# Value groups with four neighbouring tokens in a partition: matmuls over every fourth column, stores in runs of 2 KB

## The chip, the cores and the metric

The kernel runs as one program on all 8 cores of one Trainium2 chip. The metric is the device time in microseconds of the slowest core, from one execution to the next. Engines are named as the profile names them: PE is the matrix engine and PEld its weight loads, DVE the vector engine, ACT the scalar engine, POOL GpSimd, SP the engine that issues most DMAs (its rows read SPq).

## The reference

Two images of 128 channels and 64x64 pixels go through group norm, a hybrid layer (layer norm, 7x7 neighbourhood attention with 4 heads, projection, a small MLP with two more norms, residuals), and then, as tokens, through a causal linear attention and a top-2-of-8 mixture of experts. The change touches one array of the first layer: the values of the neighbourhood attention.

```python
x = x.transpose(0, 2, 3, 1)
y = _ln(x, g1, be1)
qkv = (x @ qkv_w.T + qkv_b).reshape(Bb, Hh, Ww, 3, HEADS, DH).transpose(3, 0, 4, 1, 2, 5)
q = qkv[0] * DH ** (-0.5)
kt, vt = (qkv[1], qkv[2])
Kw = kt[:, :, ih, iw, :]
Vw = vt[:, :, ih, iw, :]
attn = softmax(einsum('bnhwd,bnhwijd->bnhwij', q, Kw) + rpb[:, bih, biw])
out = jnp.einsum('bnhwij,bnhwijd->bnhwd', attn, Vw)
```

## The kernel before

Four cores share an image; each of them computes the whole first layer of its image and then its own share of the second. The program is a row of blocks that all engines leave together: an opening block (lines 452 to 830), the attention block (872 to 1157), the rest of the first layer, and the second layer. Inside a block each engine runs its own list of instructions, written by hand, and waits on semaphores.

**Y** (line 283) holds the normalised image with its channels on the 128 partitions and 72 rows of 70 tokens of float32 along them (64x64 pixels with a border). In the opening block a loop over `k` makes it band by band (8 image rows, 512 tokens). On PE (lines 817 to 830), for each `k`: `turn_y(k)` transposes four tiles of the normalised band into a bank, ACT copies it into Y (`store_y`), and then PE makes what hangs on the band before: `keys(k-1)`, one matmul with 512 moving columns, and `values` for each group of `groups_of(k-1)`.

**Values.** The 5040 tokens of `Yflat` are 45 slices of 112 (`CHK`). A group is four slices, 448 tokens (`VG`), so there are 12 groups, the last with one slice. `values` (line 355) makes a group: for each slice a matmul whose stationary operand (the one loaded by LDWEIGHTS) is the slice of Y, 128 partitions by 112 columns, and whose moving operand is the 128x128 weight `WV`. The result, 112 tokens by 128 channels, goes to the n-th quarter of a PSUM bank. A float32 matmul appears in the trace as two passes, each a LDWEIGHTS and a MATMUL, so a group is 8 of each. `store_v` (ACT, line 361) copies the bank to SBUF, 112x512. `values_out` (SP, line 365) writes it to the DRAM array `values` in the order of tokens; it waits for `v_stored` and, through the four semaphores `v_out`, for the store of four groups before. Groups 0 to 8 are made in the opening block and stand in `vtok`; the last three are made in the attention block at steps 1, 3 and 5 (`LATE_V`, line 855) in the bank `QP` and stand in `vlate`.

**Who reads the values.** In the attention block SP issues 72 loads (`load_values`, line 302), one for a chunk of 8 rows and a strip of 14 columns: 112 tokens, 512 bytes to a partition. After 20 of them come the stores of the last three groups. `weigh` (PE, line 1090) waits for a strip's loads (`v_in`) and multiplies attention weights by the values. POOL (line 906), DVE (line 973) and ACT (line 1034) wait near the start of the attention block for the stores of groups 0 to 8 (`earlier_out`), since later buffers take the place of `vtok`.

Of the kernel before, what the change touches and what calls it, by code (L numbers as in the profile page):

```python
# [37 lines left out]
CHK = BROWS * KC  # L38
# [24 lines left out]
def wait(eng, sem, value):  # L63

    if value > 0:
        eng.wait_ge(sem, value)


def build(nc, x, xt, kept, prep, rows, rpb, laT, expw, rw, rb, expb, own, out):
    ctx = ExitStack()  # L70
    with ctx:
        def sb(stack, name, shape, dt=F32):
            return stack.enter_context(nc.sbuf_tensor(name, shape, dt))
# [213 lines left out]
        WV = sb(attn_mem, "WV", [P, P])  # L287
# [31 lines left out]
        tile = lambda t: slice(t * P, (t + 1) * P)  # L319
# [18 lines left out]
        slices = lambda i: range(VG * i, min(VG * (i + 1), SLICES))  # L338
# [3 lines left out]
        flat = vdram.rearrange("r c n -> (r c) n")  # L342
        Yflat = Y[:].rearrange("p r c -> p (r c)")
# [10 lines left out]

        def values(pe, bank, i):

            for n, j in enumerate(slices(i)):
                ins = nc.tensor.matmul(bank[0:CHK, tile(n)], Yflat[:, j * CHK:(j + 1) * CHK], WV[:], start=True, stop=True)  # L358
            ins.then_inc(v_made, 1)

        def store_v(act, bank, i, dst):
# [3 lines left out]
        def values_out(sp, i, src):  # L365

            sp.wait_ge(v_stored, i + 1)
            wait(sp, v_out[i % VBUFS], 16 * (i // VBUFS))
            sp.dma_start(flat[slices(i)[0] * CHK:(slices(i)[-1] + 1) * CHK, :].rearrange("(g p) n -> p g n", p=CHK),
                         src).then_inc(v_out[i % VBUFS], 16)  # L370

        def shift_x(m):
# [4 lines left out]
        with ExitStack() as mem:  # L377
# [77 lines left out]
            def _(sp):  # L455
# [29 lines left out]
                for i in range(groups_of(NBLK - 1)[0]):  # L485
                    values_out(sp, i, vtok[:, i])
# [277 lines left out]
            def _(pe):  # L764
# [52 lines left out]
                for k in range(NBLK):  # L817
                    turn_y(k)
                    if k == NBLK - 3:
                        pe.wait_ge(rows_done, 2)  # L820
                        queries(pe, PREP[0], 0)
                    if k:
                        wait(pe, y_stored, k)
                        wait(pe, k_stored, k - 2)
                        keys(pe, KP[(k - 1) % 2], k - 1)
                        for i in groups_of(k - 1):
                            pe.wait_ge(wide_ready, 3)
                            wait(pe, v_stored, i - 1)
                            values(pe, VP[i % 2], i)
# [4 lines left out]
        with ExitStack() as mem:  # L834
# [39 lines left out]
            @block.sync  # L874
            def _(sp):
                for n, (ch, s) in enumerate(value_loads):
                    if n == OUT_AT:
                        for i in groups_of(NBLK - 1):
                            values_out(sp, i, late_values(i))
                    load_values(sp, ch, s)  # L880

                sp.dma_start(LW[:], laT).then_inc(late_in, 16)
                sp.dma_start(EW[:], expw).then_inc(late_in, 16)
                sp.dma_start(RW[:], rw).then_inc(late_in, 16)
                sp.dma_start(v_bias[:], rows[:, ROWS.index("lbv"), :].broadcast_to([P, P])).then_inc(late_in, 16)
                sp.dma_start(RB[:], rb.broadcast_to([P, NE])).then_inc(late_in, 16)
                sp.wait_ge(late_set, EBX_ZERO)
                for t in range(T):
                    sp.dma_start(EBX[t * NE:(t + 1) * NE, t, :], expb).then_inc(late_in, 16)
# [167 lines left out]
            def _(pe):  # L1057
# [56 lines left out]
                for g in range(PAIRS):  # L1114
# [4 lines left out]
                    if m == 0 and s in LATE_V:  # L1119

                        pe.wait_ge(k_stored, NBLK)
                        pe.wait_ge(v_stored, LATE_V[s])
                        values(pe, QP, LATE_V[s])
# [45 lines left out]
        tile = lambda t: slice(t * P, (t + 1) * P)  # L1169
# [694 lines left out]
```

## Time and profile before

| | |
|---|---|
| median of 3 runs | 273.72 us (272.44 to 280.46) |
| the profiled execution, its own time | 274.83 us |
| span of its slowest core, core 7 | 273.0 us, mean granted clock 0.976 |
| spans of the other cores | 269.4 to 272.7 us |
| busy over the span: PE, DVE, ACT, POOL | 84%, 71%, 64%, 56% |
| opening block on core 7 | about 0 to 56.2 us |
| attention block on core 7 | about 56.5 to 166 us |
| DMA | 18867 packets, 16.44 MB; 17158 of the packets under 2 KB |

The profile is one execution. A row of the timeline is a start, a length and a group of like instructions; the length of a group of matmuls reaches from the first one's start to the last one's end. The ends of matmuls are modelled: one pass of 128 columns is shown as 272 ns, but the next starts 0.109 us later. So the pace is read from starts. Idle time before an instruction stands in square brackets with what released it.

### The profile page before, as it was taken

The numbers are of one execution on the slowest core, as the hardware profiler recorded it, in microseconds if no ns is written. First come the engines' busy times: TensorE is split into PE (matmuls) and PEld (weight loads), VectorE is DVE, ScalarE is ACT, GpSimd is POOL, SyncE is SP. The second block draws the span as 40 slices with busy tenths as digits, with TensorE's granted clock in tenths as the row PEclk, the third lists the DMA queues.
The fourth block names the chain that finished last, engine by engine and source line by source line (L and its number), as shares of the span: only waits on it lengthen the run. The fifth ranks groups of instructions, "written<-read, shape, count | busy, mean of one in ns | idle before, by whom it ended". The sixth has DMA issues, their size and how long they took to land. (4 is left out here: it accounts for less than half of the span.)

```text
span 273.0 us, 9118 instructions; the slowest of 8 cores (269.4 to 273.0 us)
## 1 busy us (share of the span) xinstructions
PE 228.5 (84%) x3186; PEld 168.7 (62%) x3186; DVE 192.8 (71%) x1010; ACT 174.7 (64%) x523; POOL 152.8 (56%) x208
## 2 busy tenths in 40 slices
PE   0266598978999999899998888949998887999994
PEld 0264385726686868586867675829887764854341
DVE  0779988245677878878888675885878734766984
ACT  1021288949997978778799945846886555253643
POOL 4264794039667888878797862584544530021453
PEclk9999999999999999999999999997999997999988
DMA  6994135442333322410000000000000000000002
GB/s 141 286 326 140 45 129 174 134 123 74 107 104 87 86 81 76 151 31 4 2 6 4 4 2 0 2 1 1 2 0 4 0 0 0 2 1 0 1 0 78
DMA packets 18867, 16.44 MB, mean 60 GB/s; under 512 B 2869, under 2 KB 17158, under 8 KB 18822
## 3 DMA queue, kind: packets, MB, share of 16 engines
q1 hardware_dynamic: 18688, 15.86, 19.9%
q8 instruction: 25, 0.41, 0.6%
q14 instruction: 20, 0.16, 0.2%
q10 hardware_dynamic: 134, 0.02, 0.1%
HBM read 11.66 MB, written 4.20 MB: 58 GB/s over the span
## 5 line engine op out<-in xcount | busy, mean ns | idle before, releaser
L1020 ACT ACTIVATE E<-S,smin 128x140 f32<-128x140 f32 x128 | 51.1, 404 | 4.4 <-DVE smin L956 3.7
L912 POOL TENSOR_TENSOR FR<-E,erec 128x280 f32<-128x280 f32 x64 | 41.5, 654 | 17.6 <-DVE erec L965 17.1
L169 POOL TENSOR_TENSOR rs<-ve,halfneg 128x4 f32<-128x4 f32 x32 | 33.0, 1030 | 29.9 <-DVE ve L161 29.7
L1087 PE MATMUL PP<-keep,FR 128*112 128x128 f32 (+2 forms) x256 | 36.2, 278 | 3.9 <-DVE PT L945 2.2
L956 DVE CUSTOM_DVE_ANT_0 S<-SP,tab 128x140 f32<-128x140 f32 x128 | 33.0, 295 | 8.1 <-PE SP L1073 7.6
L945 ACT ACTIVATE PT<-PP 112x512 f32<-112x512 f32 x48 | 28.3, 590 | 14.8 <-PE PP L1087 14.8
L1087 PEld LDWEIGHTS PP<-keep,FR 128*112 128x112 f32 (+2 forms) x256 | 26.7, 127 | 12.8 <-issue 6.8
L1073 PE MATMUL SP<-KEY,Q 32*32 32x140 f32 x1024 | 23.4, 288 | 2.5 <-PEq L377 1.2
L1020 ACT ACTIVATION_READ_ACCUMULATOR E<-S,smin 128x1 f32 x128 | 24.5, 192 | 0.0
L1073 PEld LDWEIGHTS SP<-KEY,Q 32*32 32x32 f32 x1024 | 14.0, 103 | 13.1 <-issue 10.8
L965 DVE RECIPROCAL erec<-esum 128x2 f32<-128x2 f32 x64 | 10.2, 160 | 13.0 <-ACT E L1020 12.3
L1102 PE MATMUL OP<-PT,V 112*32 112x64 f32 x1024 | 17.6, 220 | 1.3 <-issue 1.3
L1102 PEld LDWEIGHTS OP<-PT,V 112*32 112x32 f32 x1024 | 15.1, 110 | 4.2 <-issue 4.0
L554 POOL TENSOR_TENSOR trs<-tve,halfneg 128x4 f32<-128x4 f32 x8 | 8.4, 1048 | 10.8 <-DVE tve L722 10.8
L1471 POOL TENSOR_TENSOR half<-prod 128x256 f32<-128x256 f32 x8 | 5.8, 730 | 15.0 <-ACT prod L1509 15.0
L1465 POOL TENSOR_TENSOR rs<-ve,halfneg 128x4 f32<-128x4 f32 x2 | 2.0, 1008 | 21.1 <-DVE ve L1585 21.1
L237 ACT ACTIVATE att<-rT,nb,rs 128x128 f32<-128x128 f32 x32 | 13.7, 484 | 0.0
L358 PEld LDWEIGHTS VP<-WV,Y 128*112 128x112 f32 x72 | 9.7, 191 | 4.1 <-issue 4.0
L158 DVE BATCH_NORM_AGGREGATE mvs<-bn 128x2 f32<-128x6 f32 x128 | 11.8, 153 | 0.2 <-issue 0.2
L279 DVE SCALAR_TENSOR_TENSOR xT<-Z,rs,xT 128x128 f32<-128x128 f32 x28 | 7.9, 344 | 5.2 <-PE Z L184 3.4
L631 DVE BATCH_NORM_STATS2 stat<-att 128x6 f32<-128x512 f32 x8 | 5.1, 685 | 8.7 <-DMA att<-in_x 8.7
L945 DVE COPY PT<-PP 112x512 f32<-112x512 f32 x16 | 10.9, 684 | 0.4 <-PE PP L1087 0.4
(321 smaller groups left out, 602.6 us busy)
## 6 DMA issues: line engine op xcount, KB each, us to landing
V<-values SPq DMA_DIRECT2D x72, 56.0 KB
att<-in_x SPq DMA_DIRECT2D x4, 512.0 KB, 8.9
xT<-in_xt SPq DMA_DIRECT2D x4, 512.0 KB, 13.3
values<-vtok SPq DMA_DIRECT2D x9, 224.0 KB, 3.0
tab<-bias_table SPq DMA_DIRECT2D x8, 210.0 KB
bias_table<-far SPq DMA_DIRECT2D x3, 210.0 KB
EW<-in_expw SPq DMA_DIRECT2D x1, 512.0 KB
out<-oT SPq DMA_DIRECT2D x4, 128.0 KB, 1.8
```

Of the source, the lines that this page charges most:

```text
L158: inc(nc.vector.bn_aggr(mvs[k][:, d, t, :], bn[k][:, d, t, :]), f"mv{k}")
L169: inc(nc.gpsimd.tensor_tensor(rs[k][:, m, :], ve[k][:, m % 2, :], halfneg[:], ALU.pow), f"rs{k}")
L237: inc(nc.scalar.activation(xn[:, m % 2, tile(t)], rT[:, m, tile(t)], ACT.Identity, bias=nb[3][:, m, t:t + 1], scale=rs[3][:, m, t:t + 1]), ...
L358: ins = nc.tensor.matmul(bank[0:CHK, tile(n)], Yflat[:, j * CHK:(j + 1) * CHK], WV[:], start=True, stop=True)
L912: nc.gpsimd.tensor_tensor(frames[:, g % DEEP], E[:, g % DEEP], erec[:, g % DEEP, :].unsqueeze(2).broadcast_to([P, 2, NK]), ALU.mult).then_ ...
L945: ins = nc.scalar.activation(dst, src, ACT.Copy) if on_act(g) else nc.vector.tensor_copy(dst, src)
L956: nc.vector.tensor_tensor_reduce(S[:, g % DEEP, t, :], SP[h][:, t * NK:(t + 1) * NK], tab[:, g // HEADS % 2, row_class(m, t), h, :], 1.0, ...
L965: nc.vector.reciprocal(erec[:, g % DEEP, :], esum[:, g % DEEP, :]).then_inc(rec_done, 1)
L1020: nc.scalar.activation(E[:, g % DEEP, t, :], S[:, g % DEEP, t, :], ACT.Exp, bias=smin[:, g % DEEP, t:t + 1], scale=-1.0, accum_out=esum[:, ...
L1073: ins = mm(SP[h][j * NQ:(j + 1) * NQ, t * NK:(t + 1) * NK], Q[hs, m % 2, 2 * s + t, :], KEY[hs, r0:r0 + KR, s * QC:s * QC + KC], start=Tru ...
L1087: ins = nc.tensor.transpose(PP[g % 2][0:keys_in, at:at + P], FR[:, g % DEEP, begin:begin + keys_in], ident)
L1102: ins = mm(OP[hs, 2 * NQ * s:2 * NQ * (s + 1)], V[:, m + c, s, hs], PT[:, (HEADS * n + h) % PTS, c, :, j * NQ:(j + 1) * NQ], start=c == 0, ...
```

## The change

Two places change. `values` takes the same 448 tokens as before, but the g-th matmul now takes tokens g, g+4, g+8 and so on of the group: its stationary operand is still 128 partitions by 112 columns, at every fourth float32 of Y. The partition p of the bank, of `vtok` and of `vlate` then holds tokens 4p to 4p+3, which are neighbours in DRAM, and `values_out` writes them as one run of 2 KB for a partition where it wrote four runs of 512 bytes. The last group has one slice and stays as it was. The array in DRAM is the same, byte for byte, and so are its loads. The order of instructions on every engine, their number and their waits are the same; of the stores the form changes.

```diff
         def values(pe, bank, i):
 
-            for n, j in enumerate(slices(i)):
-                ins = nc.tensor.matmul(bank[0:CHK, tile(n)], Yflat[:, j * CHK:(j + 1) * CHK], WV[:], start=True, stop=True)
+            tokens, n = slices(i), len(slices(i))
+            group = Yflat[:, tokens[0] * CHK:(tokens[-1] + 1) * CHK].rearrange("p (k g) -> p g k", g=n)
+            for g in range(n):
+                ins = nc.tensor.matmul(bank[0:CHK, tile(g)], group[:, g, :], WV[:], start=True, stop=True)
             ins.then_inc(v_made, 1)
@@
             sp.wait_ge(v_stored, i + 1)
             wait(sp, v_out[i % VBUFS], 16 * (i // VBUFS))
-            sp.dma_start(flat[slices(i)[0] * CHK:(slices(i)[-1] + 1) * CHK, :].rearrange("(g p) n -> p g n", p=CHK),
+            sp.dma_start(flat[slices(i)[0] * CHK:(slices(i)[-1] + 1) * CHK, :].rearrange("(p g) n -> p g n", p=CHK),
                          src).then_inc(v_out[i % VBUFS], 16)
```

## Rows read from the trace of the kernel before

**Rows 1.** Busy time in a stretch: us; PE, PEld, DVE, ACT, POOL; clock; DMA share, GB/s.

```profile
49.00:54.50 5.50, 5.50 (x38) 4.29 (x37) 0.80 (x2) 5.30 (x11) 0.00 (x0) 1.00 0.51 141
```

**Rows 2.** Timeline of PE, opening block: start, length, instructions, [idle before, releaser].

```profile
35.10 1.91 PE L358 MATMUL VP<-WV,Y 128*112 128x128 f32 x8
...
38.41 1.91 PE L358 MATMUL VP<-WV,Y 128*112 128x128 f32 x16
...
41.48 1.03 PE L358 MATMUL VP<-WV,Y 128*112 128x128 f32 x8
42.71 0.63 PE L814 MATMUL TB<-keep,yn 128*128 128x128 f32 x4 [0.20 <-issue]
...
44.05 1.03 PE L358 MATMUL VP<-WV,Y 128*112 128x128 f32 x8
45.73 0.63 PE L814 MATMUL TB<-keep,yn 128*128 128x128 f32 x4 [0.64 <-DVE yn L733]
...
48.05 1.03 PE L358 MATMUL VP<-WV,Y 128*112 128x128 f32 x8
48.92 0.60 PE L814 MATMUL TB<-keep,yn 128*128 128x128 f32 x4
...
50.24 1.91 PE L358 MATMUL VP<-WV,Y 128*112 128x128 f32 x16
52.15 0.63 PE L814 MATMUL TB<-keep,yn 128*128 128x128 f32 x4
...
53.49 1.03 PE L358 MATMUL VP<-WV,Y 128*112 128x128 f32 x8
```

**Rows 3.** Timeline of ACT in the opening block, two of the value copies.

```profile
40.36 0.60 ACT L363 ACTIVATE vtok<-VP 112x512 f32<-112x512 f32 x1 [0.20 <-PE VP L358]
...
55.25 0.58 ACT L363 ACTIVATE vtok<-VP 112x512 f32<-112x512 f32 x1
```

**Rows 4.** Value stores, line 369: issue ns min/median/max, first and last start; landing.

```profile
L369 SPq DMA_DIRECT2D values<-vtok x9: 305/317/2583, 37.7 to 55.9; - x9
...
DMA to landing us min/median/max: 2.6/2.9/12.1
```

**Rows 5.** What SP waited for: us in total, times, longest.

```profile
SPq L66 <- DMA values<-vtok: 6.3, 3, 5.7
```

**Rows 6.** Passes of the value matmuls: ns min/median/max, first and last start, shapes.

```profile
L358 PEld LDWEIGHTS VP<-WV,Y x72: 173/177/306, 34.3 to 54.1; 128*112 128x112 f32 x72
L358 PE MATMUL VP<-WV,Y x72: 270/272/417, 35.1 to 54.3; 128*112 128x128 f32 x72
```

**Rows 7.** Passes of four other lines, with moving operands of other patterns.

```profile
L254 PE MATMUL Z<-att,W x14: 592/594/595, 168.5 to 209.6; 128*128 128x512 f32 x14
...
L347 PE MATMUL KP<-Y,WK x14: 599/601/1057, 33.4 to 53.1; 128*128 128x512 f32 x14
...
L327 PE MATMUL QP<-Y,WQ x14: 650/654/757, 57.8 to 136.8; 128*128 128x512 f32 x14
...
L1073 PE MATMUL SP<-KEY,Q x1024: 275/282/311, 56.6 to 150.8; 32*32 32x140 f32 x171
```

**Rows 8.** Timeline of PE in the second layer: eight passes of eight moving columns.

```profile
244.58 1.04 PE L1752 MATMUL G<-RW,tdT 128*128 128x8 f32 x8
```

**Rows 9.** The page's DMA queue of stores and loads: packets, MB, share of 16 engines.

```profile
q1 hardware_dynamic: 18688, 15.86, 19.9%
```

**Rows 10.** Timeline of DVE: the eighth and last score before its wait at line 973.

```profile
61.20 0.30 DVE L956 CUSTOM_DVE_ANT_0 S<-SP,tab 128x140 f32<-128x140 f32 x1
```

**Rows 11.** Timeline of ACT at the attention block's start.

```profile
65.31 0.58 ACT L363 ACTIVATE vlate<-QP 112x512 f32<-112x512 f32 x1
...
68.32 0.59 ACT L363 ACTIVATE vlate<-QP 112x512 f32<-112x512 f32 x1
```

**Rows 12.** Timeline of PE at the same place.

```profile
63.23 1.03 PE L358 MATMUL QP<-WV,Y 128*112 128x128 f32 x8
...
66.98 1.04 PE L358 MATMUL QP<-WV,Y 128*112 128x128 f32 x8
```

## The prediction

> **What bounds the kernel now.** I read the page first, then the busy time by stretch. The change works in the opening block (to 56.2 us) and in the first 20 us of the attention block, so those are what matter. At the end of the opening block PE is busy for all of 49.0 to 54.5 us and ACT for 5.30 of 5.50, DVE and POOL for almost nothing [rows 1]: PE and ACT, which hand bands to each other, set when the block ends. The timeline of PE then shows where it ever waits between 35.1 and 54.5 us: only twice in earnest, before the transposes at 42.71 and at 45.73 [rows 2]. ACT in turn waits for value matmuls at 40.36 [rows 3]. The block closes with ACT's copy of the ninth group at 55.25, ending at 55.83, and SP's issue of its store, 0.305 us [rows 3, 4]. All engines leave the block together and nothing later waits for a fixed moment, so what this block gains or loses the kernel gains or loses.
>
> **The stores.** Eleven stores (nine and two; the one-slice group stays) change from 448 packets of 512 bytes to 112 of 2 KB: 3696 packets fewer of 18688. The queue's packets take 19.9% of 16 engines over 273 us [rows 9], 869 us of one engine, 46.5 ns each; so at most 172 us of one engine, 10.7 us of all sixteen, are saved, less whatever larger packets take longer. Who would notice? A store lands 2.9 us after its issue at the median, 12.1 at most [rows 4]. SP waits 6.3 us for earlier value stores [rows 5], but the store it then issues last, at 55.86, follows ACT's copy directly and no wait of SP's. The first to wait for all nine is DVE, behind its scores, which end at 61.50 [rows 10]; ACT and POOL wait later. The last store, issued at 55.86, should land near 58.8, so 2.7 us of cover hide any gain. If that cover were gone, a landing 1 us sooner would be worth at most that 1 us. The loads of values are as before in form, number and order, and wait for stores of the first groups, long landed. What of a store stands on the path is the issue of the last one, 0.305 us [rows 4]: bounds are -0.3 (free) and +0.35 (twice as dear). I take 0, since the same engine writes as many bytes from as many partitions.
>
> **The weight loads.** 88 of the 90 passes (72 in the opening block, 16 of 18 in the attention block) now load 112 columns that lie four float32 apart. No row shows a stationary operand with a step, so I bound it by moving operands. 128 moving columns are shown as 272 ns [rows 6] and 512 in one run as 594 [rows 7]: (594-272)/384 = 0.84 ns a column, and 112 columns read in 94 ns. Keys read Y in 8 runs of 64 columns: 601 ns, 7 more. Queries read it in 64 runs of 8: 654 ns, 60 more [rows 7]. That is 0.9 ns for each run. Scores read 10 runs of 14 columns: 282 ns at the median [rows 7], where one run of 140 would be 272+12x0.84 = 282; there a jump costs nothing. So the lower bound for a step of four is nothing, the upper 0.94 ns (60/64) for each of 112 elements, 105 ns, a load of 199 ns of reading. I take the upper one: every element is then alone, and runs of 8, which pay, are nearer to that than runs of 14.
>
> The Trainium skill ("SBUF — State Buffer", the note on SBUF cachelines) says that SBUF is read in lines of 16 bytes, that reads need at least two hits on a line to run at full rate, and that each read crossing to a new line pays. Y's rows begin 12 bytes past a multiple of 8, so each run of 8 has a line that it hits once, as does each run of 64; by that rule 112 lone elements all pay, and the sum is the one below; by the runs of 14 alone it would be zero. It speaks against this change.
>
> **What a slower load costs.** Eight passes with 128 moving columns behind loads of 112 take 1.03 us [rows 2]; eight with only 8 moving columns behind loads of 128 take 1.04 [rows 8]. So the pace is that of the longer of the two reads, with about 5 ns on top: now (1.03-0.27)/7 = 0.109 us a pass, afterwards 0.199+0.005 = 0.204. That is 0.095 us more for each pass except the first of a bunch, whose load is pulled ahead under the matmul before. The seven bunches in the opening block are 8, 16, 8, 8, 8, 16 and 8 passes [rows 2]. A bunch of 8 grows by 7x0.095 = 0.67, one of 16 by 15x0.095 = 1.4 us. The first runs at half pace (1.91 us for 8 passes); at half pace the loss might double, or the clock come up under it, so I give it 1.0. Sum on PE: 1.0 + 1.4 + 0.67 + 0.67 + 0.67 + 1.4 + 0.67 = 6.5 us.
>
> What of it reaches the end? Before the transposes at 42.71 PE has come to 1.0+1.4+0.67 = 3.1 us late. Its own work used to reach 42.35 (41.48 and 8 passes of 0.109), so 0.36 us are slack: 2.7 late. Next it used to reach 44.92 and wait to 45.73, for bands that come through ACT; but ACT's copy at 40.36 had itself waited for a value group [rows 3] and now comes 2.4 later, and with it that band: 45.73+2.4 = 48.1, against 44.92+2.7+0.67 = 48.3 for PE's own. 2.6 late. From there: +0.67 at 48.05 and +1.4 at 50.24 make 4.7, less 0.16 of idle before 52.15: 4.5, and +0.67 for the ninth group: 5.2. PE's last value pass used to end at 54.52, ACT's copy of it to begin at 55.25 [rows 2, 3], so 0.7 us are covered: **the opening block ends 4.5 us later**. If ACT had no such cover it would be 5.2.
>
> In the attention block two bunches grow by 0.67. The first used to end at 64.26, its copy to start at 65.31; it is covered. The second ended at 68.02, its copy began at 68.32 [rows 11, 12]: 0.4 is left, and some of it is taken up where ACT sets the pace. I take +0.3.
>
> **Sum.** 0 for stores, +4.5, +0.3: +4.8 us. Against its own time the profiled execution would go from 274.83 (span 273.0 and 1.8 around it) to 279.6. That execution is 1.1 us above the median of the runs shown, 273.72, so I predict 278.5 us, 1.8% more.
>
> **Rivals.**
> - *A strided load costs nothing.* For it: runs of 14 are free, the load has a reading port of its own by the way it overlaps, and 0.84 ns a column may leave time for a fresh line each time. Against: the queries' 60 ns. Then nothing on a path changes but the last issue: 273.7, between 273.2 and 274.3. Chance 0.28.
> - *Slower by over 2%: a lone element costs more than in the queries, or load and matmul no longer overlap.* In the queries each lone element stands between two runs, which can hide part of its price; here 112 follow each other. If a pass cost load plus matmul, 0.199+0.107 = 0.306 us, each would lose 0.197, the block about (0.197/0.095) x 6.5 = 13.5 less 2 of slack and cover, and the attention block 1: +12, so 286. It goes past 2% as soon as the loss of a pass is over about 0.105 us, against the 0.095 taken. Full form: chance 0.07.
> - *The stores were what holds something back.* For it: 12.1 us of landing and SP's 5.7 us wait. Against: nobody but SP waits, and SP has caught up by the last store. Worth up to 1 us in landings and 0.3 in issue, 272.5. Chance 0.04.
>
> **How the numbers follow.** The forecast has the rest, 0.61, and its own range is 276.5 to 280.5, from 0.065 to 0.13 us a pass. About 2% is what a measurement of this kernel can tell from no change, 5.5 us. In the forecast a bit over a quarter lies above it, 0.17, with the second rival 0.24. Faster by over 2% needs 5.5 us from stores that hide behind 2.7 us of cover: 0.03. Within 2%: 0.73. The range goes from the middle of the first rival to the forecast's upper end: 273.2 to 281.
>
> **What the next profile would show.** Right: LDWEIGHTS of the value line at some 280 ns for 177, bunches of 8 at about 1.7 us for 1.03 and of 16 at about 3.3, ACT waiting longer for VP, the opening block ending near 60.7, keys and queries unchanged. The load at 177 ns and bunches of 1.03 make the first rival. DMA packets should fall to about 15170, a store's issue tell what its form costs, and SP's wait for stores shrink with no engine behind it gaining. The prediction is wrong in its walk if the bunches grow and the block's end does not follow, and wrong in its premise if the attention block, after its first 15 us, changes its length.

## The result, and the profile after

| | before | changed |
|---|---|---|
| median, first measurement | 273.31 us | 279.18 us |
| ratio, first measurement | | 1.0209, interval 1.0137 to 1.0281 |
| ratio, measured a second time | | 1.0170, interval 1.0126 to 1.0214 |
| ratio, a third time | | 1.0139, interval 1.0086 to 1.0192 |
| profiled execution, span of the slowest core | 274.83, 273.0 us | 279.87, 277.9 us |

The change makes the kernel slower, by 1.4 to 2.1%, that is by 3.8 to 5.7 us. The prediction said 278.5 us, +4.8. The ratios leave out executions in which the cores of one die show a lower granted clock and the time is some per cent longer; each median of the first measurement contains one such execution of four, and the trace of `stores_only` below is one (cores 2 and 3 at 0.935 and 0.960).

The page of the changed kernel (slowest core: core 3): packets, the queue of stores and loads, and the two passes of the value matmuls, which are now line 360 (busy us, mean ns of one):

```profile
DMA packets 15171, 16.44 MB, mean 59 GB/s; under 512 B 2869, under 2 KB 12230, under 8 KB 15126
...
q1 hardware_dynamic: 14992, 15.86, 18.8%
...
L360 PEld LDWEIGHTS VP<-WV,Y 128*112 128x112 f32 x72 | 16.0, 300 | 3.8 <-issue 3.8
...
L360 PE MATMUL VP<-WV,Y 128*112 128x128 f32 x72 | 15.5, 367 | 0.0
```

The 3696 packets are gone, and the queue's share fell from 19.9% [rows 9] to 18.8%. The weight loads are what changed on an engine: 300 ns in the mean. Line 360 alone, by duration (min/median/max), shows 303 where [rows 6] had 177:

```profile
L360 PEld LDWEIGHTS VP<-WV,Y x72: 278/303/311, 35.5 to 60.0; 128*112 128x112 f32 x72
L360 PE MATMUL VP<-WV,Y x72: 270/370/421, 36.3 to 60.1; 128*112 128x128 f32 x72
```

For the walk through the opening block take core 7, as in [rows 2]. Timeline of PE on core 7 of the changed kernel:

```profile
35.01 1.76 PE L360 MATMUL VP<-WV,Y 128*112 128x128 f32 x8
...
37.92 3.36 PE L360 MATMUL VP<-WV,Y 128*112 128x128 f32 x16
...
42.44 1.72 PE L360 MATMUL VP<-WV,Y 128*112 128x128 f32 x8
43.99 0.60 PE L816 MATMUL TB<-keep,yn 128*128 128x128 f32 x4
...
45.31 1.71 PE L360 MATMUL VP<-WV,Y 128*112 128x128 f32 x8
46.86 0.60 PE L816 MATMUL TB<-keep,yn 128*128 128x128 f32 x4
...
49.15 1.71 PE L360 MATMUL VP<-WV,Y 128*112 128x128 f32 x8
50.70 0.60 PE L816 MATMUL TB<-keep,yn 128*128 128x128 f32 x4
...
52.02 3.37 PE L360 MATMUL VP<-WV,Y 128*112 128x128 f32 x16
55.22 0.60 PE L816 MATMUL TB<-keep,yn 128*128 128x128 f32 x4
...
56.54 1.71 PE L360 MATMUL VP<-WV,Y 128*112 128x128 f32 x8
...
59.64 1.25 PE L1075 MATMUL SP<-KEY,Q 32*32 32x140 f32 x64 [0.52 <-PEq L379]
```

A bunch of 8 takes 1.71 us, one of 16 3.37, where it was 1.03 and 1.91. The first starts at the same moment as before, 35.0. From there the lateness grows: the transposes that were at 42.71, 45.73, 48.92 and 52.15 are at 43.99, 46.86, 50.70 and 55.22: 1.3, 1.1, 1.8 and 3.1 us late. (The second bunch even starts 0.5 us sooner than before, 37.92 for 38.41, since PE's clock came up sooner on this core; more on that below.) Both idle gaps in [rows 2], 0.20 and 0.64, are gone: PE now never waits between its bunches. The attention block's first score goes from 56.58 to 59.64.

Who waits instead: ACT's copies, for the value matmuls. Timeline of ACT on the same core:

```profile
39.67 0.60 ACT L365 ACTIVATE vtok<-VP 112x512 f32<-112x512 f32 x1 [0.43 <-PE VP L360]
...
41.32 0.60 ACT L365 ACTIVATE vtok<-VP 112x512 f32<-112x512 f32 x1 [1.06 <-PE VP L360]
...
50.90 0.60 ACT L365 ACTIVATE vtok<-VP 112x512 f32<-112x512 f32 x1 [0.85 <-PE VP L360]
...
58.29 0.60 ACT L365 ACTIVATE vtok<-VP 112x512 f32<-112x512 f32 x1 [0.51 <-PE VP L360]
```

The last of these was at 55.25 without a wait [rows 3]. So the 0.7 us of cover at the block's end are eaten.

One core is one sample: when the cores start differs by microseconds, and the slowest is not always the same. The table below takes, on each of the eight cores, the starts of the first value pass, the first score pass and the last pass that weighs values, and gives the median over the cores of the stretches between them.

| kernel, one profiled execution | first value to first score, us | first score to last weighing, us | LDWEIGHTS of values, median ns |
|---|---|---|---|
| before | 21.6 | 107.7 | 177 |
| changed | 25.2 | 108.6 | 303 |
| changed, second measurement | 25.3 | 108.7 | 303 |
| changed, third measurement | 24.7 | 108.7 | 303 |
| reads_only | 24.7 | 108.3 | 303 |
| reads_again | 25.4 | 108.6 | 303 |
| stores_only | 21.6 | 107.6 | 177 |
| two | 21.5 | 108.0 | 182 |
| three | 22.4 | 107.9 | 241 |
| opening_only | 25.3 | 107.8 | 303 (opening block) |
| late_only | 21.4 | 108.9 | 177 (opening block) |
| padded | 25.0 | 108.0 | 177 |
| shifted | 21.4 | 107.4 | 177 |

For the change: +3.6 us in the first stretch, +0.9 in the second, together 4.5, which is a ratio of 1.017. Its other two traces give 4.7 and 4.1.

The stretches scatter, and the starts on single cores show from where. Timeline of PE on core 0, the kernel before:

```profile
33.91 1.42 PE L358 MATMUL VP<-WV,Y 128*112 128x128 f32 x8
...
36.48 1.91 PE L358 MATMUL VP<-WV,Y 128*112 128x128 f32 x16
...
55.44 1.25 PE L1073 MATMUL SP<-KEY,Q 32*32 32x140 f32 x64 [1.23 <-PEq L377]
```

The same core in the changed kernel:

```profile
33.17 1.91 PE L360 MATMUL VP<-WV,Y 128*112 128x128 f32 x8
...
37.02 3.37 PE L360 MATMUL VP<-WV,Y 128*112 128x128 f32 x16
...
58.78 1.25 PE L1075 MATMUL SP<-KEY,Q 32*32 32x140 f32 x64 [0.55 <-PEq L379]
```

From the first bunch to the second PE takes 2.4 to 3.8 us before and 2.9 to 3.9 after, the longer the later its clock comes up from the lower level. Before, this made no difference: core 0 with 2.57 and core 7 with 3.31 both come to their first score after 21.5 us. In the changed kernel it does: core 0 with 3.85 needs 25.61, core 7 with 2.91 needs 24.63. From the second bunch to the first score the changed kernel takes 21.71 to 21.76 us on all eight cores, and on all cores of its other two executions and of reads_only, reads_again and opening_only; the kernel before takes 17.92 to 19.05. So before, PE had waits that took up a late start. Now its own list of work sets the length of the block, and a late start goes through whole.

The attention block has a sharper measure too. From the first score to the first pass that weighs values it is 13.24 to 13.27 us on seven cores before, and 14.01 to 14.04 on all cores changed, 0.77 more; to the eighth of its 16 weighings 56.96 to 57.02 on the same seven, and 57.7 to 57.8, again 0.77 more. Only behind that do the cores scatter by a microsecond and over, before as after, so the table's figures for the second stretch are good to a few tenths at best.

### The profile page after: what moved, and what is told of

Its sections match the earlier page's. It is cut to its first block and busy times, and to the rows that moved or that the text cites. A ratio compares the mean times of both kernels' runs of the same rounds, so it can differ in the third digit from the quotient of the medians.

```text
span 277.9 us, 9118 instructions; the slowest of 8 cores (271.8 to 277.9 us)
## 1 busy us (share of the span) xinstructions
PE 232.9 (84%) x3186; PEld 175.4 (63%) x3186; DVE 192.5 (69%) x1010; ACT 175.0 (63%) x523; POOL 152.5 (55%) x208
## 3 DMA queue, kind: packets, MB, share of 16 engines
q1 hardware_dynamic: 14992, 15.86, 18.8%
## 5 line engine op out<-in xcount | busy, mean ns | idle before, releaser
L1089 PE MATMUL PP<-keep,FR 128*112 128x128 f32 (+2 forms) x256 | 36.3, 278 | 3.2 <-DVE PT L947 2.2
L360 PEld LDWEIGHTS VP<-WV,Y 128*112 128x112 f32 x72 | 16.0, 300 | 3.8 <-issue 3.8
L360 PE MATMUL VP<-WV,Y 128*112 128x128 f32 x72 | 15.5, 367 | 0.0
```

Of the source, the lines that this page charges most:

```text
L360: ins = nc.tensor.matmul(bank[0:CHK, tile(g)], group[:, g, :], WV[:], start=True, stop=True)
L1089: ins = nc.tensor.transpose(PP[g % 2][0:keys_in, at:at + P], FR[:, g % DEEP, begin:begin + keys_in], ident)
```

## The experiments

The first theory: a weight load over every fourth float32 is slow, PE carries the loss, and the stores are hidden. The rivals: the stores have a part; any step costs, not just one that leaves each element alone; the loss is more than PE's time.

### One half of the change at a time

**reads_only.** The changed kernel with the stores of before:

```diff
-            ... .rearrange("(p g) n -> p g n", p=CHK),
+            ... .rearrange("(g p) n -> p g n", p=CHK),
```

> The matmuls over every fourth column as in the change, the stores in four runs of 512 bytes as before (the values then stand in DRAM in another order than they are read, so the attention output is not the reference's; all work is done). If the weight loads are the cause: LDWEIGHTS of the value line at 303 ns, bunches of 8 passes at 1.71 us, the same loss as the whole change, about +4.4 us (ratio 1.016 against the kernel before). If the stores had a part in the loss: less than that, down to no change.

Measured: 1.0102 (1.0055 to 1.0149). The weight loads are those of the change:

```profile
L360 PEld LDWEIGHTS VP<-WV,Y x72: 278/303/312, 33.7 to 57.4; 128*112 128x112 f32 x72
```

The loss is clear, but the ratio stood well below the change's first 1.021, measured elsewhere. So both were put on one chip:

> The changed kernel beside the next one on one chip, since reads_only gave 1.010 and the change 1.017 on different chips. If the weight loads are all of it: both at the same ratio within 0.003, near 1.015. If the 2 KB stores cost something beside slow loads: this one 0.007 above the next.

> Matmuls of the change, stores of before, once more (values in another order in DRAM than they are read). If the weight loads are all of it: the ratio of the changed kernel within 0.003. If the stores have a part: 0.007 below it.

Measured: the change 1.0139 (1.0086 to 1.0192), the reads alone 1.0164 (1.0115 to 1.0214). The 0.007 that the stores would have to cost isn't there; the order is even the other way round, inside the intervals, and so it is in the opening block of the two traces (24.7 and 25.4 us). As far as the intervals tell, the reads carry the whole loss.

**stores_only.** The kernel before with the stores of the change:

```diff
-            ... .rearrange("(g p) n -> p g n", p=CHK),
+            ... .rearrange("(p g) n -> p g n", p=CHK),
```

> The matmuls over neighbouring columns as before, the stores in one run of 2 KB for a partition (the values then stand in DRAM in another order than they are read, so the attention output is not the reference's; all work is done). If the weight loads are the cause and the stores are covered: LDWEIGHTS at 177 ns, packets at 15171, time of the kernel before within 0.5 us (ratio 0.998 to 1.002). If the stores hold something back: 1 us faster (0.996). If their form costs something: 1 to 4 us slower.

Measured: 0.9993 (0.996 to 1.0025). Its page and its value loads:

```profile
DMA packets 15171, 16.44 MB, mean 60 GB/s; under 512 B 2869, under 2 KB 12230, under 8 KB 15126
```

```profile
L358 PEld LDWEIGHTS VP<-WV,Y x72: 173/177/310, 33.8 to 54.0; 128*112 128x112 f32 x72
```

A fifth of all packets fewer, and no gain that can be measured: the stores were covered, as priced. The interval leaves room for 1.1 us of gain and 0.7 of loss at most.

### What about the step costs

**two.** Two neighbours in a partition, so every second column and runs of 1 KB:

```diff
+                g = min(2, len(slices(i)))
+                first = slices(i)[0] + n // g * g
+                pair_of = Yflat[:, first * CHK:(first + g) * CHK].rearrange("p (k g) -> p g k", g=g)
+                ins = nc.tensor.matmul(bank[0:CHK, tile(n)], pair_of[:, n % g, :], WV[:], start=True, stop=True)
...
+            run = flat[...].rearrange("(h p g) n -> p h (g n)", p=CHK, g=g)
+            sp.dma_start(run, src.rearrange("p (h g) n -> p h (g n)", g=g)).then_inc(v_out[i % VBUFS], 16)
```

> Two neighbouring tokens in a partition: weight loads over every second column (8 bytes apart), stores in runs of 1 KB. If what costs is an element that is alone within 16 bytes: nothing is alone here, LDWEIGHTS stays at 177 ns and the time that of the kernel before (ratio 0.998 to 1.002). If any step between elements costs as in the change: LDWEIGHTS at 303 ns and +4.4 us (1.016).

Measured: 1.0021 (0.9983 to 1.006).

```profile
L361 PEld LDWEIGHTS VP<-WV,Y x72: 178/182/306, 33.6 to 53.7; 128*112 128x112 f32 x72
```

182 ns for 177: a step as such costs 5 ns for 112 elements. "Any step costs as much as this one" has fallen.

**three.** Every third column, the stores as before:

```diff
+                cols = Yflat[:, first:first + CHK] if few else Yflat[:, first:first + 3 * CHK].rearrange("p (k g) -> p g k", g=3)[:, n % 3, :]
```

> Weight loads over every third column (12 bytes apart), stores as before; each group makes some of its tokens twice and leaves others out, so the attention output is not the reference's, the number of operations is that of the kernel before. If an element alone within 16 bytes costs: half of the elements are alone, so half of the 126 ns that the step of four added, LDWEIGHTS at about 240 ns, pace 0.155 us, and about half of the loss, +2 us (1.007). If any step over two costs the same: 303 ns and +4.4 us. If the price goes with the bytes spanned: three quarters, 270 ns.

Measured: 1.0000 (0.9966 to 1.0033).

```profile
L361 PEld LDWEIGHTS VP<-WV,Y x72: 229/241/306, 34.1 to 55.9; 128*112 128x112 f32 x72
```

241 ns, as the rule of the lone element said (240); 270 and 303 are out. With a step of 12 bytes, of four elements two share 16 bytes and two are alone. The time was missed: half of the loss was expected, 2 us, and the ratio shows none, 0.9 us at most by its interval; the traces have +0.8 in the opening block and +0.36 up to the first weighing. Two of its bunches, core 3:

```profile
51.23 2.58 PE L361 MATMUL VP<-WV,Y 128*112 128x128 f32 x16
...
54.96 1.35 PE L361 MATMUL VP<-WV,Y 128*112 128x128 f32 x8
```

With 1.91 and 1.03 before, two bunches of 16 and four of 8 make 2.6 us more on PE. The walk in the prediction holds some 2 us of slack and cover, and that takes up most of it. The loss isn't in proportion to the price.

**moving.** Is it the same on the other operand? The keys' matmul reads its moving columns of Y in steps of 2, 4 and 8:

```diff
+            band = Y[:, m * BROWS + PADT:(m + 1) * BROWS + PADT, R:R + W]
...
+            if m in (3, 6):
+                nc.tensor.matmul(bank[:], WK[:], band.rearrange("p r (k g) -> p g r k", g=4), ...)
```

> Values as before; the keys' matmul reads its 512 moving columns of Y over every 2nd (bands 2, 5), 4th (3, 6) and 8th column (4, 7), so keys stand in another order and the attention output is not the reference's. If an element alone within 16 bytes costs on this port as on the other, (303-177)/112 = 1.1 ns: a pass of 512 goes from 600 ns to 600 for every 2nd column, and to 1160 for every 4th and 8th alike. By the queries' 0.9 ns it is 1070. If the price grows with the step: the 8th dearer than the 4th.

It ran once, 275.68 us, so its time says nothing; its trace was wanted. The keys' passes of 512 columns, by line: 351 has a step of 2, line 353 of 4, line 355 of 8 (ns min/median/max):

```profile
L351 PE MATMUL KP<-Y,WK x4: 631/632/634, 40.1 to 50.8; 128*128 128x512 f32 x4
L353 PE MATMUL KP<-Y,WK x4: 1067/1077/1084, 42.6 to 54.5; 128*128 128x512 f32 x4
L355 PE MATMUL KP<-Y,WK x2: 1071/1082/1092, 47.2 to 48.1; 128*128 128x512 f32 x2
```

Steps of 4 and 8 cost the same, nearly double. A step of 2 costs 38 ns over the 594 of one unbroken run; 16 elements at the ends of its runs are alone (15 ns), the rest is 0.04 ns a column, as in the 5 ns above. With a step of 4 it is (1077-594)/512 = 0.94 ns for each column, the price that the queries had shown and not the 1.1 that the rise of 126 ns in a shown LDWEIGHTS had suggested. The pace of the value bunches gives nearly the same: the 16 passes from 52.02 to the transposes at 55.22 are one quick interval of 0.11 us and 15 of (3.20-0.11)/15 = 0.206; less 5 ns and the 94 of reading that leaves 107 ns for 112 elements, 0.96 ns.

**shifted.** The kernel before with Y begun one float32 further on; no step, run or count changes, only where runs begin (and what lies behind Y moves by 16 bytes):

```diff
-        Y = sb(attn_mem, "Y", [P, YH, PW])
+        shifted = sb(attn_mem, "Y", [P, YH * PW + 4])
+        Y = shifted[:, 1:YH * PW + 1].rearrange("p (r c) -> p r c", c=PW)
...
-        Yflat = Y[:].rearrange("p r c -> p (r c)")
+        Yflat = shifted[:, 1:YH * PW + 1]
```

> The kernel before with Y begun one float32 further on, nothing else. Its rows of 70 float32 then put the image's columns at 0 or 8 bytes past a multiple of 16, so no run of 8 that the queries read, and no run of 64 that the keys read, has an element alone within 16 bytes, while the number of runs stays. If the price is that of the lone element: a pass of the queries falls from 654 to 594 ns, one of the keys from 601 to 594, and the value loads gain 1 ns for the first element of a slice. If the price is that of a new run: 654 and 601 as before. The time: 9 passes pairs of queries give back 0.12 us each on PE, mostly covered, 0 to -0.5 us (ratio 0.998 to 1.000).

Measured: 0.9976 (0.9945 to 1.0007). The queries (line 328 here) and the keys (348):

```profile
L328 PE MATMUL QP<-Y,WQ x14: 592/592/697, 57.9 to 139.0; 128*128 128x512 f32 x14
```

```profile
L348 PE MATMUL KP<-Y,WK x14: 592/592/1062, 33.8 to 53.2; 128*128 128x512 f32 x14
```

654 and 601 ns [rows 7] became 592 and 592, with 64 and 8 runs as before. So it was never the jump from run to run: it was the one element that each misplaced run left alone in a unit of 16 bytes. Nor is it the number of such units: every second row now begins 8 bytes past a multiple of 16, where a run of 8 still lies on three of them, and costs nothing. The Trainium skill ("SBUF — State Buffer", the note on SBUF cachelines) asks for at least two hits on a line of 16 bytes, and here the trace agrees: with no lone element left, both passes take what one unbroken run takes, 592 against 594 ns. The price for each crossing to a new line, which the prediction takes from the same note, doesn't show: the runs of every second row still cross as often as before and cost nothing, and in `two` every second element stands on a new line for 5 ns in all.

The time may be 0.2% better; the interval just reaches no change, so it isn't shown. In the traces a part is: from the first score to the eighth weighing five of eight cores take 56.5 us, where the kernel before, `two` and `stores_only` take 57.0.

### Where the loss is paid

**change_again, opening_only, late_only.** The change once more; the change in the nine groups of the opening block alone; in the last three alone (late_only has == in place of <):

```diff
+            if band_of[i] < NBLK - 1:
+                ... every n-th column, "(p g) n -> p g n" in the store
+            else:
+                ... as before
```

> The changed kernel as it is, once more beside the next three on one chip. By the traces so far: the stretch from the first value pass to the attention block's first score 3.6 us longer than before, the attention block up to 1 us, together +4.4 us, a ratio of 1.016. If the first measurement's 1.021 is the true size, some 1.3 us more come from elsewhere.

> Only the nine groups of the opening block made and stored as in the change, the last three as before. If both places pay as the walk says: +3.6 to +4 us (ratio 1.014). If the attention block carries more than the traces show: well under that.

> Only the last three groups, in the attention block, made and stored as in the change, the nine of the opening block as before. By the difference of the whole change (1.017) and the opening block's part (1.013): +1 us (1.003 to 1.004), all of it between the first score and the last weighing of values; by the walk of the prediction: +0.3 us (1.001).

Measured: 1.0170 (1.0126 to 1.0214), 1.0132 (1.0082 to 1.0183) and 1.0040 (1.0012 to 1.0069), the first two beside each other, the third in a later measurement. The parts make up the whole: 1.3% and 0.4%, 3.6 and 1.1 us. The attention block pays 0.8 us by the stretch to its eighth weighing and 1.1 by the time (0.3 to 1.9), not the 0.3 of the prediction. Where, shows the timeline of late_only, PE on core 7, whose first score is at 56.37 (56.58 before):

```profile
63.01 1.81 PE L361 MATMUL QP<-WV,Y 128*112 128x128 f32 x8
...
66.31 0.62 PE L1094 MATMUL PP<-keep,FR 128*112 128x128 f32 x4 [0.25 <-POOL FR L919]
66.76 1.81 PE L361 MATMUL QP<-WV,Y 128*112 128x128 f32 x8
...
70.39 1.10 PE L1109 MATMUL OP<-PT,V 112*32 112x64 f32 x64
...
72.99 1.14 PE L327 MATMUL QP<-Y,WQ 128*128 128x512 f32 x2
```

The same places in the kernel before, core 7:

```profile
66.52 0.62 PE L1087 MATMUL PP<-keep,FR 128*112 128x128 f32 x4 [1.02 <-POOL FR L912]
...
69.83 1.10 PE L1102 MATMUL OP<-PT,V 112*32 112x64 f32 x64
...
72.44 1.15 PE L327 MATMUL QP<-Y,WQ 128*128 128x512 f32 x2
```

The first slow bunch is taken up: PE's wait for POOL falls from 1.02 to 0.25, and the second bunch starts where it did, counted from the first score (66.76-56.37 = 10.39 against 66.98-56.58 = 10.40). The second is not: the weighing comes 14.02 us after the first score instead of 13.25, the queries 16.62 instead of 15.86, 0.8 late. That isn't won back: all eight cores of late_only reach the first weighing after 14.01 to 14.03 us and the eighth after 57.7 to 57.8, 0.77 later than the kernel before at both. I had left half of that bunch to ACT's pace. It passed on whole, and so did the same bunch's 0.65 us in `padded` (below) and 0.36 in `three`, which reach the first weighing 0.65 and 0.36 later. Which engines hand the delay on wasn't traced.

**padded.** Is it PE's time alone? The kernel before, with groups 1 to 10 first making three of their own matmuls once over, with loads over neighbouring columns:

```diff
+            if 0 < i < VGROUPS - 1:
+                for n, j in list(enumerate(slices(i)))[0:3]:
+                    nc.tensor.matmul(bank[0:CHK, tile(n)], Yflat[:, j * CHK:(j + 1) * CHK], WV[:], start=True, stop=True)
```

> The kernel before, with each of groups 1 to 10 beginning with three of its own four matmuls a first time over (six passes more, 0.65 us; the output stays the same), so PE gets +5.2 us in the opening block where the change gave it +5.6, at the same places, with weight loads over neighbouring columns. If the loss is PE's time and nothing else: ACT waits for VP and the block grows as in the change, +3.3 us, +4 us in all (ratio 1.014). If strided reads also disturb other engines' reads or the stores: this one loses clearly less than the change.

Measured: 1.0100 (1.0056 to 1.0143). On core 7, what ACT's copies waited for in 34 to 61 us (us in total, times, longest), first padded, then the changed kernel:

```profile
ACT vtok L366 <- PE VP L361: 4.0, 6, 1.0
```

```profile
ACT vtok L365 <- PE VP L360: 4.2, 6, 1.1
```

5.2 us of plain PE work in the opening block lengthen it by 3.4 (table: 25.0), the change's 5.6 us by 3.6. The two act alike: ACT waits the same six times. The ratio's centre is 0.4% under the 1.014 expected and its interval, which rests on four executions, reaches it. The sharper measure is the stretch from the second bunch to the first score: 21.31 to 21.36 us on the eight cores here, 21.71 to 21.76 in the changed kernel. The difference of 0.4 is that of the work on PE, 5.6 less 5.2. So strided reads cost the opening block nothing beside PE's own time, to within 0.1 us.

## Why the prediction was right, and where not

- **The stores, 0.** Right: 0.9993 alone. The issue of a store took 304 ns at the median where it had taken 317 (core 7), and so the bounds of -0.3 and +0.35 weren't needed. SP's wait for earlier value stores shrank only from 6.3 to 5.6 us on core 7.
- **The weight load.** Right in mechanism and size: a pass every 0.206 us against 0.204, bunches of 1.71 and 3.37 us against 1.7 and 3.3. Only the shown length of a load was off, 303 ns for the 280 expected. The upper bound, one lone element as in the queries, was the value; runs of 14, which gave the lower one, begin 0 or 8 bytes past a multiple of 16, leave no element alone and so said nothing about this read.
- **The first bunch, +1.0 us on PE.** Wrong: where it ran at half pace it cost nothing. See the same core in both kernels (core 3, granted clock 0.50 over the whole bunch in both): before,

```profile
34.84 1.91 PE L358 MATMUL VP<-WV,Y 128*112 128x128 f32 x8
```

  and changed:

```profile
36.34 1.91 PE L360 MATMUL VP<-WV,Y 128*112 128x128 f32 x8
```

  This was the step "at half pace the loss might double". At half pace the slowest load is 311 ns with lone elements and 306 to 311 without. On the three cores where the clock came up within the bunch before, it took 1.20 to 1.57 us; the changed kernel's three traces show none under 1.75, so there it may cost up to half a microsecond.
- **The opening block, +4.5.** The mechanism was right, the size off by that one term: +3.6 over the cores. Without the 1.0 the prediction's own walk gives 3.5. Slack and cover, 2 us by the walk, were 5.6-3.6 = 2.0. What the walk didn't have is that the clock's coming up now moves the block: the time to the second bunch, no longer taken up by waits, shifts it by 1 us from core to core.
- **The attention block, +0.3.** Mis-sized: +0.8. The first bunch was covered, as said; the second, grown by 0.67 on paper and by 0.77 in the trace (1.81 us for 1.04, where bunches in the opening block take 1.71), passed on whole. The delay arises before the first weighing and stays the same to the eighth, so the block changes its length by what happens in its first 15 us, as assumed.
- **The sum, +4.8.** 4.4 by the two stretches (3.6 and 0.8), 4.6 by the second measurement, 5.9 between the medians of the first, 3.8 in the third. The two missed terms, -0.9 and +0.5, partly cancelled; the closeness of the sum is in part luck.
- **The rivals.** "A strided load costs nothing" fell with 303 ns. Load and matmul still overlap: the pace is that of the load alone, so "slower by over 2%" didn't come by its mechanism, though the first measurement's centre lies at 2.1%. "The stores held something back" fell with stores_only.

Open: why the first measurement stands 1.1 and 1.9 us above the other two. Its interval covers both, and its trace gives 4.5 where theirs give 4.7 and 4.1, so I take it for scatter between executions. The opening block is one source of it, since a late clock, worth up to 1 us on a core, now goes through; that it is this source isn't shown.

## What to carry to other kernels

Read PE's float32 operands so that each 16 bytes are touched at least twice. A step of 2 is nearly free (5 ns for 112 elements), a step of 3 pays for half of the elements (weight loads only were tried), and 4 for all on either operand, as does 8 on the moving one; a run that begins at the wrong place pays once a run. Before fewer and larger stores are bought with such a read, look for an engine that waits for the stores; here nobody did, and 3696 packets fewer brought nothing that could be measured. Price a longer operation by walking to the end of its block: of 5.6 us on PE in the opening block 3.6 arrived, of 2.6 about 0.8.

## What was not expected of the hardware

At half pace lone elements are hidden: 1.91 us for 8 passes with them and without. This is the lower of the clock's two levels, 1.2 and 2.4 GHz: on core 3 the granted clock over the first bunch is 0.50 in both kernels (34.8 to 36.8 us before, 36.3 to 38.3 changed). PE had waited 3.4 us ahead of the transposes before it. (On core 7 of the kernel before the stretch is given as 1.00, but the passes have the same spacing.) At full pace a column takes 0.84 ns and a lone one 0.84+0.95 = 1.8, so 112 of them take 200. At half pace a column takes (1057-417)/384 = 1.67 ns by the longest passes of [rows 6, 7], so the 128 moving columns take 213, and a load of 200 stays behind them. Had the lone element's price been added to the 1.67, a load would take 293 ns and the bunch 2.5 us. So a lone element takes at most 213/112 = 1.9 ns at half pace too. That looks like a fetch of 16 bytes that takes about 1.8 ns whatever PE's clock; it is a reading of these numbers, no run varied that clock alone.

And moving an array by 4 bytes took 62 ns off each pass of another line's matmul, 9% of it, without a change in any step, run or count.
